# A grouped adapter kernel on one core: the table moved by SyncE, W0 made on GpSimd, two chunks turned amid the first z, and the last y in other banks

## The diff under test

SyncE moves the table instead of ScalarE, behind its loads of the chunks. SyncE also loads x of slots 1 and 2 before the table has been moved, by reading their rows of the unmoved table. W0 is loaded into a part of `w_turned` (chunk 2 of the first adapter takes `x_turned` in its place); adding the identity to it and making its residue are GpSimd's work instead of VectorE's. TensorE turns chunks 6 and 7 between the two halves of the tiles of z's first half instead of ahead of it. The last slot's first half of y is summed in `z_ps` banks instead of `y_ps`, and waits no more for the y of the slot before it. The diff, without the changed calls that only hand the banks on:

```diff
--- before.py
+++ after.py
@@ -80,21 +80,21 @@
         w0_all = sb("w0_all", [P, NCOND, 2, C], F32R)
         w0_parts = sb("w0_parts", [P, 2, 2 * C], F32R)
 
-        w0_nat = x_turned[1][:].rearrange("p t c -> p (t c)").rearrange("p (n d) -> p n d", d=C)
-
         before, ones, col2, *hot = [x_turned[0][:, 2 + k] for k in range(5)]
         z_parts = sb("z_parts", [P, NH, 2, HALF], F32R)
         y = [sb(f"y{h}", [P, T]) for h in range(2)]
 
 
 
-        first_nat = [w_nat[:, 0], w_nat[:, 1], w_turned[:, 0], w_turned[:, 1], y[0][:], y[1][:], w_nat[:, 0], w_nat[:, 1]]
+        w0_nat = w_turned[:, 0].rearrange("p (n d) -> p n d", d=C)
+        first_nat = [w_nat[:, 0], w_nat[:, 1], x_turned[1][:].rearrange("p t c -> p (t c)"), w_turned[:, 1], y[0][:], y[1][:], w_nat[:, 0], w_nat[:, 1]]
         OWN_PLACE = 6
 
         X0 = "x of slot 0"
         TURN_ORDER = [0, 1, X0, 2, 3, 4, 5, 6, 7]
         TURN_OF = {what: i for i, what in enumerate(TURN_ORDER)}
         FOR_FIRST_HALF = 5
+        LAST_TURNS = 2
 
 
         ids_i = sb("ids_i", [P, 2], I32)
@@ -148,6 +148,8 @@
         first_banks = [[bank(f"first_ps{n}") for n in range(NH)]] + y_ps
         z_banks = [z_ps, first_banks[0]]
         TURNS = len(first_banks)
+
+        last_y_banks = [z_banks[0], y_ps[1]]
         ranks_ps, counts_ps = z_ps[0][:, 0:NAD], z_ps[1][:, 0:NAD]
         firsts_ps, seconds_ps = z_ps[0][:, P:P + 5], z_ps[1][:, P:P + 5]
 
@@ -339,6 +341,14 @@
             for c in range(6, CHUNKS_PER_GROUP):
                 add_1_to_first(c)
 
+            pool.wait_ge(w0_loaded, 2 * 16)
+            nc.gpsimd.tensor_tensor(w0_nat, w0_nat,
+                                    two_ident[:].rearrange("p (n d) -> p n d", n=1).to_broadcast([P, NCOND, C]),
+                                    ALU.add).then_inc(w0_with_1, 1)
+            pool.wait_ge(w0_hi_made, 1)
+            nc.gpsimd.tensor_tensor(w0_all[:, :, 1], w0_nat, w0_all[:, :, 0].bitcast(F32),
+                                    ALU.subtract).then_inc(w0_lo_made, 1)
+
             def keep_xt_lo(s, h):
 
                 stores, = look(pool, s, STORES)
@@ -414,14 +424,22 @@
                 sp.dma_start(x_in[0][k * C:(k + 1) * C, :], x_rows[bass.ds(sample * C, C), :]).then_inc(x0_loaded, 16)
             for c in range(2, CHUNKS_PER_GROUP):
                 load_first(c)
-            sp.wait_ge(table_moved, 16)
-
-            def load_x(s, h, turned=None):
-
-
-                samples = look(sp, s, SAMPLE_A, SAMPLE_B)
-                if turned is not None:
-                    sp.wait_ge(x_is_turned, turned)
+            sp.wait_ge(table_made, 1)
+            sp.dma_start(slot_row[:, 1:LOOKED_UP + 1, :], table_i[0:LOOKED_UP]).then_inc(table_moved, 16)
+
+            def load_x(s, h):
+
+                load_samples(look(sp, s, SAMPLE_A, SAMPLE_B), h)
+
+            def load_early_x(s, h):
+
+                _, samples = nc.values_load_multi_w_load_instructions(
+                    table_i[s:s + 1, SAMPLE_A:SAMPLE_B + 1], engines=[sp.engine], min_val=0, max_val=B - 1,
+                    skip_runtime_bounds_check_because="the table is made on the chip, of clipped indices")
+                load_samples(samples, h)
+
+            def load_samples(samples, h):
+
                 for half, sample in enumerate(samples):
                     for a in range(BLOCKS):
                         to = x_in[h][a * BLOCK:(a + 1) * BLOCK, half * HALF:(half + 1) * HALF]
@@ -453,18 +471,23 @@
 
             def slot(j, h):
                 s = 2 * j + h
-                load_x(s + 2, h, turned=s + 1)
+                sp.wait_ge(x_is_turned, s + 1)
+                load_x(s + 2, h)
                 load_chunks(s + 1)
 
+            load_early_x(1, 1)
+            sp.sem_inc(x_loaded[0], PER_X)
+
+            sp.wait_ge(first_turned, NH * TURN_OF[X0] + NH)
+            load_early_x(2, 0)
+
+            sp.wait_ge(table_moved, 16)
             pairs_past = look_pairs_past(sp)
-            load_x(1, 1)
-
             sp.wait_ge(table_ready, 1)
             sp.wait_ge(groups_ready, 1)
             sp.wait_ge(first_turned, NH * len(TURN_ORDER))
-            sp.sem_inc(x_loaded[0], PER_X)
             load_chunks(0)
-            slot(0, 0)
+            load_chunks(1)
             slot(0, 1)
             with sp.Fori(0, pairs_past) as i:
                 slot(i + 1, 0)
@@ -526,13 +549,13 @@
                 if last:
                     mm.then_inc(z_summed, 1)
 
-            def sum_y(s, pair, halves=range(NH)):
+            def sum_y(s, pair, banks=y_ps, halves=range(NH)):
 
                 for n in halves:
                     for k in range(2):
                         pe.wait_ge(w0_placed, 2 * s + k + 1)
                         pe.wait_ge(z_lo_made, PER_Z * s + 2 * n + k + 1)
-                        mm = nc.tensor.matmul(y_ps[n][k if pair else 0][:], w0_parts[:, k], z_parts[:, n, k],
+                        mm = nc.tensor.matmul(banks[n][k if pair else 0][:], w0_parts[:, k], z_parts[:, n, k],
                                               start=pair or k == 0, stop=pair or k == 1)
                         mm.then_inc(y_summed, 1)
 
@@ -564,15 +587,19 @@
             nc.tensor.matmul(firsts_ps, hot[0], vals[:], start=True, stop=True)
             nc.tensor.matmul(seconds_ps, hot[1], vals[:], start=True, stop=True).then_inc(gathered, 1)
 
-            for i in range(1, len(TURN_ORDER)):
+            for i in range(1, len(TURN_ORDER) - LAST_TURNS):
                 turn_first(i)
 
             pe.wait_ge(table_made, 1)
             stores = look_first_stores(pe)
 
             def first_half(pair):
+
                 pe.wait_ge(first_lo_made, NH * FOR_FIRST_HALF)
-                sum_z(0, 0, 0, pair)
+                sum_z(0, 0, 0, pair, range(0, KT // 2))
+                for i in range(len(TURN_ORDER) - LAST_TURNS, len(TURN_ORDER)):
+                    turn_first(i)
+                sum_z(0, 0, 0, pair, range(KT // 2, KT))
 
             def other_half(pair):
                 pe.wait_ge(chunk_lo_made, CHUNKS_PER_GROUP)
@@ -593,11 +620,10 @@
             def last_half(pair):
 
                 sum_z(1, 1, buf, pair, range(0, KT // 2))
-                pe.wait_ge(y_made, PER_Y * (2 * pairs_past) + (2 + MADE_AHEAD))
-                sum_y(s, pair, (0,))
+                sum_y(s, pair, last_y_banks, (0,))
                 sum_z(1, 1, buf, pair, range(KT // 2, KT))
                 pe.wait_ge(y_made, PER_Y * (2 * pairs_past) + (PER_Y + MADE_AHEAD))
-                sum_y(s, pair, (1,))
+                sum_y(s, pair, last_y_banks, (1,))
 
             for_both(stores, last_half)
 
...
@@ -677,10 +703,7 @@
                 keep_xt_hi(s + 2, h)
                 store_y(act, before, 1 - h)
 
-            keep_first_hi(0)
-            act.wait_ge(table_made, 1)
-            act.dma_start(slot_row[:, 1:LOOKED_UP + 1, :], table_i[0:LOOKED_UP]).then_inc(table_moved, 16)
-            for i in range(1, len(TURN_ORDER)):
+            for i in range(len(TURN_ORDER)):
                 keep_first_hi(i)
             act.wait_ge(w0_with_1, 1)
             nc.scalar.activation(w0_all[:, :, 0], w0_nat, ACT.Copy).then_inc(w0_hi_made, 1)
@@ -705,9 +728,9 @@
             _, sample, stores = look(act, s, SAMPLE_A, STORES)
 
             def last_half(pair):
-                across(s, 1, 0, pair)
+                across(s, 1, 0, pair, last_y_banks)
                 keep_z_hi(s, 1, 1)
-                across(s, 1, 1, pair)
+                across(s, 1, 1, pair, last_y_banks)
 
             with act.If(stores > 1):
                 last_half(True)
...
@@ -938,13 +961,8 @@
             for i in range(1, TURN_OF[X0]):
                 keep_first_lo(i)
             keep_x0_lo(TURN_OF[X0])
-            for i in range(TURN_OF[X0] + 1, len(TURN_ORDER) - 1):
+            for i in range(TURN_OF[X0] + 1, len(TURN_ORDER)):
                 keep_first_lo(i)
-            dve.wait_ge(w0_loaded, 2 * 16)
-            nc.vector.tensor_tensor(w0_nat, w0_nat,
-                                    two_ident[:].rearrange("p (n d) -> p n d", n=1).to_broadcast([P, NCOND, C]),
-                                    ALU.add).then_inc(w0_with_1, 1)
-            keep_first_lo(len(TURN_ORDER) - 1)
 
             dve.wait_ge(table_moved, 16)
             nc.vector.tensor_tensor(slot_row[:, 1:LOOKED_UP, CHUNKS], slot_row[:, 1:LOOKED_UP, CHUNKS],
@@ -953,14 +971,13 @@
             nc.vector.tensor_copy(slot_row[:, 1:LOOKED_UP + 1, CHUNKS_BEFORE], slot_row[:, 0:LOOKED_UP, CHUNKS]
                                   ).then_inc(table_ready, 1)
             dve.wait_ge(table_ready, 1)
-            dve.wait_ge(w0_hi_made, 1)
-            nc.vector.tensor_tensor(w0_all[:, :, 1], w0_nat, w0_all[:, :, 0].bitcast(F32), ALU.subtract).then_inc(w0_lo_made, 1)
             dve.wait_ge(first_lo_made, NH * len(TURN_ORDER))
             dve.sem_inc(x_is_turned, 1)
             dve.sem_inc(xt_lo_made, 1)
             dve.sem_inc(chunk_lo_made, CHUNKS_PER_GROUP)
+            turn_x(0, 1)
+
```

(5 more changed lines are left out.)

## The program it belongs to

```python
# x: (128, 64, 1024) f32, ids0: (128,) of 0..15, ids1: (128,) of 3..7
# L0_cond_weights: (16, 64, 64), L1_cond_weight: (8, 1024, 1024)
W = L0_cond_weights[ids0]
x = x + einsum('bct,bcd->bdt', x, W)
w = L1_cond_weight[ids1]
x = x + einsum('bsi,boi->bso', x, w)
```

## The kernel as it stood

| | |
|---|---|
| time, median of 3 runs | 802.09 us (801.84 to 802.85) |
| the profiled execution: time, span | 801.83 us, 800.1 us |
| PE busy | 780.0 us (97%) |
| DVE busy | 593.5 us (74%) |
| ACT busy | 455.8 us (57%) |
| POOL busy | 249.7 us (31%) |
| mean granted TensorE clock | 0.997 of full speed |
| share of PE in the chain that ended last | 92% |

### One profiled run, no edit

How to read it: one execution, slowest core, us unless ns; L and a number is a source line. 1 busy time by engine, 2 the same in 40 slices (tenths; PEclk the granted TensorE clock), 3 DMA queues, 4 the chain that set the end, 5 groups by cost and what they waited for, 6 DMA issues and landing times.

```text
span 800.1 us, 19241 instructions
## 1 busy us (share of the span) xinstructions
PE 780.0 (97%) x3448; PEld 644.1 (80%) x3449; DVE 593.5 (74%) x708; ACT 455.8 (57%) x772; POOL 249.7 (31%) x156
## 2 busy tenths in 40 slices
PE   4999999999999999999999999999999999999996
PEld 4778888888888888888888888888888888888884
DVE  6868897788887567888876788887566756766665
ACT  2545666566566555665755566566554654555554
POOL 2144444243542212345431243452122122122210
PEclk9999999999999999999999999999999999999998
DMA  7244444344523324444333434532332233233223
GB/s 262 62 126 133 134 143 137 120 121 146 152 92 95 105 80 134 122 149 135 101 104 105 132 114 138 154 101 82 105 105 79 65 105 102 61 99 105 73 85 80
DMA packets 73955, 90.89 MB, mean 114 GB/s; under 512 B 13781, under 2 KB 64470, under 8 KB 73942
## 3 DMA queue, kind: packets, MB, share of 16 engines
q1 hardware_dynamic: 63490, 57.97, 23.4%
q10 hardware_dynamic: 10452, 32.78, 14.6%
HBM read 57.15 MB, written 33.55 MB: 113 GB/s over the span
## 4 chain that ended last, share of the span: by engine, by line
PE 92%; DVE 3%; issue 1%; DMA 1%; SPq 1%; ACT 0%; ACTq 0%; POOL 0%; DVEq 0%; POOLq 0%
PE first_ps L522 14%; PE first_ps L523 14%; PE z_ps L522 14%; PE z_ps L523 14%; PE z_ps L525 14%; PE first_ps L525 13%; PE y_ps L535 7%; DMA w_nat<-in_L_cond_weight_dram 1%; DVE w_lo L735 1%; SPq L428 0%; DVE y L909 0%; SPq L445 0%; DVE z_parts L902 0%; DVE x_turned L894 0%; PE first_ps L503 0%
## 5 line engine op out<-in xcount | busy, mean ns | idle before, releaser
L347 POOL TENSOR_TENSOR xt_lo<-x_turned,xt_hi 128x1024 fp32r<-128x1024 f32 x61 | 146.7, 2406 | 262.4 <-ACT xt_hi L632 259.9
L522 PE MATMUL z_ps<-w_hi,xt_hi 128*128 (+1 forms) x528 | 205.9, 390 | 0.4 <-issue 0.3
L522 PE MATMUL first_ps<-w_hi,xt_hi 128*128 x528 | 205.6, 389 | 0.3 <-POOL xt_lo L347 0.3
L523 PE MATMUL z_ps<-w_lo,xt_hi 128*128 (+1 forms) x528 | 205.4, 389 | 0.0
L523 PE MATMUL first_ps<-w_lo,xt_hi 128*128 x528 | 205.4, 389 | 0.0
L909 DVE TENSOR_TENSOR y<-y_ps,y 64x512 f32<-64x512 f32 x256 | 176.0, 689 | 32.8 <-ACT y L648 26.7
L525 PE MATMUL z_ps<-w_hi,xt_lo 128*128 (+1 forms) x512 | 199.2, 389 | 0.0
L525 PE MATMUL first_ps<-w_hi,xt_lo 128*128 x480 | 186.7, 389 | 0.0
L648 ACT ACTIVATE y<-y_ps 64x512 f32<-64x512 f32 x256 | 151.5, 593 | 12.2 <-issue 2.4
L637 ACT ACTIVATE z_parts<-first_ps 64x512 fp32r<-64x512 f32 x132 | 78.4, 594 | 130.2 <-PE y_ps L535 101.5
L637 ACT ACTIVATE z_parts<-z_ps 64x512 fp32r<-64x512 f32 x132 | 78.4, 594 | 126.9 <-PE y_ps L535 91.1
(11 more groups left out here) (130 smaller groups left out, 354.2 us busy)
## 6 DMA issues: line engine op xcount, KB each, us to landing
x_in<-in_x_dram SPq DMA_DIRECT2D x536, 64.0 KB, 2.5
out_dram<-y ACTq DMA_DIRECT2D x124, 256.0 KB, 3.6
w_nat<-in_L_cond_weight_dram SPq DMA_DIRECT2D x128, 128.0 KB
w_nat<-in_L_cond_weight_dram SPq DMA_DIRECT2D x4, 512.0 KB, 5.5
w_turned<-in_L_cond_weight_dram SPq DMA_DIRECT2D x2, 512.0 KB, 5.6
y<-in_L_cond_weight_dram SPq DMA_DIRECT2D x2, 512.0 KB, 7.0
x_turned<-in_L_cond_weights_dram SPq DMA_DIRECT2D x2, 256.0 KB, 4.1
x_in<-in_x_dram SPq DMA_DIRECT2D x2, 256.0 KB, 4.0
```

What stands on the lines that cost most here:

```text
L347: nc.gpsimd.tensor_tensor(xt_lo[h][:], x_turned[h][:], xt_hi[h][:].bitcast(F32), ALU.subtract).then_inc(xt_lo_made, 1)
L522: nc.tensor.matmul(to, xt_hi[h][:, t, :], whi, start=(t == 0), stop=False)
L523: mm = nc.tensor.matmul(to, xt_hi[h][:, t, :], wlo, start=False, stop=last and not pair)
```

## On the chip

Change in run time: -0.41%.

The changed kernel takes 799.23 us (median of 6 runs, 797.98 to 799.66) against 802.37 us (median of 6, 801.84 to 802.85): 3.1 us less, a ratio of 0.9959 with a 95% interval of 0.9946 to 0.9972. The profiled execution took 797.98 us, the shortest of the six, with a span of 796.2 us against 800.1.

A forecast was written before the change was run, and what follows sets the result against it. The prediction took the kernel as bound by TensorE from 24.93 us on, with time to gain only at the start, few waits and end: 802.1 - 1.6 - 1.3 - 0.4 = 798.8 us, range 797.5 to 800.6.

The forecast's parts named there:

- The sum of 798.8 us: Whole kernel: 802.1 us less 1.6 at the start, 1.3 at the end and 0.4 for chunks loaded earlier.
- 1.6 us at the start: Start: z begins 4.0 us earlier, less 2.4 us for turning chunks 6 and 7 amid z, leaves 1.6 us.
- 0.4 us for the earlier chunks: Near 55 us: earlier loads of the next group's chunks may remove the 0.54 us wait and the one behind it; counted 0.4.
- The first product z starts near 20.9 us: Start: with SyncE moving the table, residues follow 2.0 us earlier and z can start near 20.9 instead of 24.93 us.
- the two chunks turned amid it cost 2.4 us: First half of z: the turns of chunks 6 and 7 no longer precede z but still take 2.42 us amid it.
- VectorE and ScalarE keep up behind: Behind z's start: both engines have to keep up so that 1.6 us of the start's gain remain.
- the residue of slot 1's x ends near 34.1 us: End of slot 0: GpSimd's 2.40 us residue should end near 34.1 us, just before slot 0 ends near 34.4.
- The strongest way to the other side: Start: W0's two GpSimd passes, about 2.4 us each, delay W0 and slot 1's residue; 5 us late gives about 804 us.
- The place of the two turns: Start: turning chunks 6 and 7 amid z lets z start earlier; 4.0 less 2.4 us leaves 1.6 us.
- The last slot's y in free banks: End: z's free banks remove TensorE's 1.30 us wait for the former slot's y, and following work keeps up; 1.3 us.

The follow-up runs named there:

- 797.85: Masked changed kernel with both edits: chunks 6 and 7 turned ahead of z, and GpSimd waiting for the finished table before W0's residue; 797.85 us, ratio 0.9941.

## Afterwards

### Why the prediction was right in its time, and where its steps were not

- **The outcome and its main cause.** The change took the kernel from 802.37 to 799.23 us. In the profiled execution, 3.9 us shorter, it gains 2.1 us in two slots behind the start, where x of slots 1 and 2, and behind it the next group's first chunk, is loaded earlier (two thirds of that is shown by putting the loads back, see below), 1.4 us since the last slot's y is summed in banks that are free, and only 0.55 us at the start; 0.2 us is lost in small amounts in the loop. The start could have given some 3 us, and loses most of it to one collision: VectorE's copy of 70 numbers, 0.22 us before, takes 2.27 us beside GpSimd's pass over W0, and TensorE waits 1.9 us for what stands behind it. The kernels that tell the causes apart share a mask on the numbers that are looked up, which changes no value; with the mask alone the changed kernel took 799.93 us. With GpSimd's pass also moved behind the table it took 797.06 us instead of 799.93, and the copy 0.22 us. In the profiles of these two the second slot starts 3.1 us apart, of which some 1.4 are a low clock that followed the wait in the slower one.
- **The sum of 798.8 us** was 0.4 us from the median, but two of its terms were wrong by over a microsecond each, in opposite directions: 1.6 us at the start were 0.55, and 0.4 us for the earlier chunks were 2.1. That it came so close is partly luck; it was not right step by step.
- **The first product z starts near 20.9 us instead of 24.93, and the two chunks turned amid it cost 2.4 us.** Right or better: 20.23 us and 1.7 us.
- **VectorE and ScalarE keep up behind, the residue of slot 1's x ends near 34.1 us, and 1.6 us is gained at the start.** This step failed: the residue ended at 35.5 us and slot 1 started 0.55 us sooner than before. I had added up GpSimd's two passes as time on GpSimd, and had taken VectorE's instructions at their old durations. With W0 on GpSimd the two engines now work side by side at a moment when VectorE's short copy is on TensorE's path. The strongest way to the other side named GpSimd's two passes as the danger, but as lateness of the residue and not as a hold on another engine.
- **The place of the two turns (chunks 6 and 7 amid z instead of ahead of it).** It was taken as a plain gain of the start. As the change has it, it costs: with the turns ahead of z and all else the same the kernel took 797.28 us instead of 799.93, in part again by that clock. The turns amid z make the last residues later, so that the copy falls just behind the start of GpSimd's pass (27.06 us against 26.80) instead of ahead of it (25.32 against 25.70), and the first half of z ends earlier, so that TensorE is there to wait. Once the copy is free, the profiles put the turns amid z at 0.24 to 1.0 us of gain, by which kernel with the turns ahead they are compared with; the times (797.06 us against 797.28 and 797.85) overlap too much to prove it.
- **Chunks loaded earlier: counted as 0.4 us.** The mechanism was right and the size was not: 2.1 us. I read only the idle time that the rows list (0.54 and 0.32 us), and took about half of it as a chance. The distances between starts tell more: near 55 us it is 2.51 us from the first of four y matmuls to the matmul behind them, where it is else 0.91, and some 0.3 us more is lost near 48 us. With x of slots 1 and 2 loaded late again, y's matmuls were stalled for 1.4 us near 55 and 79 us and the kernel took 801.08 us instead of 799.93. The remaining 0.7 us is not traced to any one edit.
- **The last slot's y in free banks: 1.3 us.** Right: 1.42 us in the profiles, and 1.1 us by the medians when the old banks and the wait were put back (801.04 us instead of 799.93).
- **Why the collision.** The copy was held to the end of GpSimd's pass (29.33 and 29.24 us) in every profile where it started behind that pass, and was not where it started first. By the Trainium skill, "SBUF — State Buffer", section "Who interferes with whom", VectorE and GpSimd share a pair of ports that is locked for a whole instruction: a copy of VectorE can enter a mode that needs the pair, and then waits for the GpSimd instruction that holds it; whoever issues first has the pair. The traces agree in that the copy waited for the end of the pass. That GpSimd waits where VectorE is first, no run here shows: where the copy came first, it had ended before the pass began (25.55 and 25.70 us with the turns ahead). Not every VectorE instruction is held: a transpose ran beside the same pass in 2.22 us, against 2.16 on average.

### What to carry to other kernels

When work moves to GpSimd, look up what VectorE does at the same time: a tiny copy on the critical path may take as long as the whole GpSimd pass that started just ahead of it (2.27 us instead of 0.22 here), and one wait that orders the two can be worth more than the move gained. Read the price of a wait from the distances between the starts of matmuls, not from the idle time that is listed alone. An edit that lets TensorE arrive earlier is worth nothing unless the signals it waits for are earlier too; here undoing it was worth 2.65 us, in part because the clock then stayed up.

### What the runs showed of the hardware that I had not expected

- An int32 copy of 1x70 elements took 2.27 us behind the start of a GpSimd pass of 2.44 us, in four profiles out of four with that order (the changed kernel, the mask alone, x loaded late, the last y in its old banks), and 0.22 or 0.23 us in the four where it came first or alone (the kernel before among them).
- A wait of 1.9 us, with 1.7 us of turns and a dozen matmuls before it, was followed, at once or a few matmuls later, by eight or nine matmuls 0.38 to 0.43 us apart in three profiles (the mask alone, x loaded late, the last y in its old banks), with a granted clock of 0.57 from 30 to 32 us with the mask alone and of 0.50 from 31.5 to 33 us with x loaded late, and by matmuls at full clock in the changed kernel's own profile. It may happen in some executions of a kernel and not in others: the six runs of the changed kernel range from 797.98 us (mean clock 0.998) to 799.66 us (0.996). That this is the reason for their spread is likely, but only one of them has a profile. By the Trainium skill, "TensorE: Matmul & The Clock Gate", section "What's actually happening", the clock has just two levels, 1.2 and 2.4 GHz, and the number of slow matmuls at a kernel's start differs between runs of one kernel. With the first the profiles agree (0.50 and 1.00 of full speed); the second no run here shows, as each kernel has one profile.
